# Self attention in one transformer stack: key tiles in pairs, single-bank row-maximum products, four direct row sums, output scaled on GpSimd

**Profiler page.** How to read it: one execution, slowest core, us unless ns; L and a number is a source line. 1 busy time by engine, 2 the same in 40 slices (tenths; PEclk the granted TensorE clock), 3 DMA queues, 4 the chain that set the end, 5 groups by cost and what they waited for, 6 DMA issues and landing times. The chain is left out here.

```text
span 4056.0 us, 51312 instructions
## 1 busy us (share of the span) xinstructions
PE 3742.9 (92%) x20224; PEld 2383.5 (59%) x20224; DVE 2445.6 (60%) x2825; ACT 1679.5 (41%) x2905; POOL 1798.6 (44%) x493
## 2 busy tenths in 40 slices
PE   7996999999999999999998589887899999968887
PEld 6883444444444444444442467665788888856665
DVE  5546777777777777777772465663643344236666
ACT  2111666666666666666665133333211111113343
POOL 0002788778877887778777021121100000003333
PEclk9995999999999999999999799998999999989999
DMA  5545002020201202020000311101201000031111
GB/s 202 217 187 117 19 14 60 22 63 22 55 19 36 49 14 61 22 63 15 19 14 11 116 42 42 62 31 52 81 26 37 21 21 21 11 127 40 50 56 42
DMA packets 115659, 221.06 MB, mean 55 GB/s; under 512 B 5725, under 2 KB 22109, under 8 KB 112402
## 3 DMA queue, kind: packets, MB, share of 16 engines
q1 hardware_dynamic: 110962, 209.59, 16.7%
q10 hardware_dynamic: 4512, 8.91, 0.6%
HBM read 134.08 MB, written 83.89 MB: 54 GB/s over the span
## 5 line engine op out<-in xcount | busy, mean ns | idle before, releaser
L715 DVE TENSOR_REDUCE b_part_max<-b_psum 128x1 f32<-128x1024 f32 x1024 | 1205.9, 1219 | 486.5 <-PE b_psum L606 486.0
L701 ACT ACTIVATE b_probs<-b_psum 128x512 f32<-128x512 f32 x2048 | 1115.2, 595 | 702.4 <-PE b_psum L622 694.6
L540 POOL TENSOR_TENSOR b_added<-b_added,b_probs 128x2048 f32<-128x2048 f32 x288 | 1327.1, 4608 | 138.3 <-ACT b_probs L701 101.8
L622 PE MATMUL b_psum<-b_q_stack,b_k_stack 98*128 98x512 f32 x2048 | 769.2, 448 | 21.0 <-ACT b_probs L701 21.0
L622 PEld LDWEIGHTS b_psum<-b_q_stack,b_k_stack 98*128 98x128 f32 x2048 | 344.7, 188 | 627.9 <-ACT b_probs L701 418.6
L606 PE MATMUL b_psum<-b_k_stack,b_q_stack 96*128 96x512 f32 x2048 | 591.8, 408 | 32.6 <-DMA b_k_stack<-k_hi_scratch 26.3
L632 PE MATMUL b_psum<-b_probs,b_v 128*32 128x512 f32 x4096 | 545.8, 605 | 0.0
L606 PEld LDWEIGHTS b_psum<-b_k_stack,b_q_stack 96*128 96x128 f32 x2048 | 389.4, 194 | 157.3 <-DVE b_part_max L715 42.5
L1597 ACT ACTIVATE m_relu<-m_psum,m_b 128x512 f32<-128x512 f32 x128 | 88.1, 688 | 544.7 <-PE m_psum L114 538.3
L540 POOL TENSOR_TENSOR b_added<-b_probs 128x2048 f32<-128x2048 f32 x32 | 146.9, 4590 | 285.1 <-ACT b_probs L701 285.1
L1510 POOL TENSOR_TENSOR m_rstd<-m_veps,minus_half 128x4 f32<-128x4 f32 x8 | 11.5, 1440 | 574.8 <-DVE m_veps L1625 574.8
(11 more groups left out here) (209 smaller groups left out, 5251.5 us busy)
## 6 DMA issues: line engine op xcount, KB each, us to landing
b_q_stack<-q_hi_scratch SPq DMA_DIRECT2D x64, 256.0 KB, 4.4
b_k_stack<-k_hi_scratch SPq DMA_DIRECT2D x16, 1024.0 KB, 12.9
a_xin<-x ACTq DMA_DIRECT2D x8, 1024.0 KB, 9.4
xn_scratch<-a_xn SPq DMA_DIRECT2D x8, 1024.0 KB, 6.1
q_hi_scratch<-a_qThi SPq DMA_DIRECT2D x8, 1024.0 KB, 4.0
q_lo_scratch<-a_qTlo SPq DMA_DIRECT2D x8, 1024.0 KB, 6.1
k_hi_scratch<-a_kThi SPq DMA_DIRECT2D x8, 1024.0 KB, 4.2
k_lo_scratch<-a_kTlo SPq DMA_DIRECT2D x8, 1024.0 KB, 8.8
```

Source lines behind the costliest of these rows:

```text
L540: pool.tensor_tensor(total, first_term, probs[g % PBUF][:], ALU.add).then_inc(adds, 1)
L622: pe.matmul(psum[:, SCORE_BANKS + n % SB, :], kst[place(s)[1]][:, h, kt * P:(kt + 1) * P], qst[s % QBUF][:, h, :], start=True, stop=True). ...
L701: act.activation(probs[g % PBUF][:, h, :], psum[:, SCORE_BANKS + n % SB, :], ACT.Exp, scale=SCALE).then_inc(exped, 1)
L715: dve.tensor_reduce(part_max[s % 2][:, u // PARTS, u % PARTS:u % PARTS + 1], psum[:, first:first + WIDE, :].rearrange("p b n -> p (b n)"), ...
```

**Timings so far.**

| what | before |
|---|---|
| runs, us | 4060.88 median (4057.78 to 4062.53) |
| profiled execution, us | 4057.84 |
| its span, us | 4056.0 |
| busy in the span: PE, DVE, ACT, POOL | 92%, 60%, 41%, 44% |
| mean granted TensorE clock | 0.966 |
| L540 adds on GpSimd | 320 |
| L639 direct-sum matmul instructions | 1280 |

**Task.**

```
q = _ln(q, g_sa, b_sa)
q = q + _mha(q, q, q, sa_wq, sa_wk, sa_wv, sa_wo)
# in _mha, for each head:
scores = einsum('bhqd,bhkd->bhqk', qh, kh) / sqrt(dh)
attn = softmax(scores, axis=-1)
o = einsum('bhqk,bhkd->bhqd', attn, vh)
```

**Change tried.** Two key tiles are taken together: per pair TensorE issues eight scores and eight units in the order `USUSUSUSUSUSSUSU`, then weighs both tiles of the pair before. A unit is now 512 keys on one bank, so there are 64 a step in place of 32, with three banks for units and three for scores. Tiles 6, 10, 13 and 15 are direct, and GpSimd adds twelve tiles (eleven additions). The output is multiplied on GpSimd, after the addition of tile 8. There are seven probability buffers. The turn of the maxima sits in the middle of the seventh pair.

```diff
-    QBUF, PBUF = 4, 6
-    WIDE = 2
-    PARTS = CHUNKS // WIDE
-    UNITS = TILES * GROUP * PARTS
+    QBUF, PBUF = 4, 7
+    UNITS = TILES * GROUP * CHUNKS
...
-    UB, SB = 2, 2
+    UB, SB = 3, 3
...
-    DIRECT = (6, 9, 11, 13, 15)
+    DIRECT = (6, 10, 13, 15)
...
-    TURN_AT = 12
-    EARLY = (KT - TURN_AT) * PER_KT
-    TURN_LAG = PER_KT
-    COPY_AT, SUM_AT, SPLIT_AT, SPREAD_AT, SCALE_AT = 1, 3, 4, 7, 10
+    PAIRS = KT // 2
+    ORDER = "USUSUSUSUSUSSUSU"
+    PER_PAIR = ORDER.count("U")
+    TURN_AT = 6
+    EARLY = (PAIRS - TURN_AT) * PER_PAIR
+    TURN_LAG = PER_PAIR // 2
+    COPY_AT, SUM_AT, SPLIT_AT, SPREAD_AT, SCALE_AFTER = 1, 1, 2, 4, 8
...
         def _(pool):
+            def scale_o(s):
+                pool.wait_ge(inv_steps, 3 * s + 3)
+                pool.wait_ge(o_copied, s + 1)
+                pool.tensor_tensor(o_sb[s % 2][:], o_sb[s % 2][:], inv[:], ALU.mult).then_inc(o_made, 1)
...
                     pool.tensor_tensor(total, first_term, probs[g % PBUF][:], ALU.add).then_inc(adds, 1)
+                    if kt == SCALE_AFTER and s > 0:
+                        scale_o(s - 1)
...
-                for w in range(WIDE):
-                    cols = slice((c * WIDE + w) * 512, (c * WIDE + w + 1) * 512)
-                    last = pe.matmul(psum[:, UNIT_BANKS + n % UB * WIDE + w, :], qst[s % QBUF][0:STACK, h, t * P:(t + 1) * P],
-                                     kst[b][0:STACK, h, cols], start=True, stop=True)
-                last.then_inc(unit_filled, 1)
+                pe.matmul(psum[:, UNIT_BANKS + n % UB, :], qst[s % QBUF][0:STACK, h, t * P:(t + 1) * P],
+                          kst[b][0:STACK, h, c * 512:(c + 1) * 512], start=True, stop=True).then_inc(unit_filled, 1)
...
-                for kt in range(KT):
-                    todo = units_in(s, kt)
-                    for h in range(GROUP):
-                        score(s, kt, h)
-                        if h == 1:
-                            for step, u in todo:
+                for j in range(PAIRS):
+                    scores = iter([(kt, h) for kt in (2 * j, 2 * j + 1) for h in range(GROUP)])
+                    units = iter(units_in(s, j))
+                    for i, what in enumerate(ORDER):
+                        if what == "S":
+                            score(s, *next(scores))
+                        else:
+                            for step, u in islice(units, 1):
                                 unit(step, u)
-                    if kt == TURN_AT and s + 1 < ALL_STEPS:
-                        turn(s + 1)
-                    if kt > 0:
-                        weigh(s, kt - 1)
+                        if j == TURN_AT and ORDER[:i + 1].count("U") == TURN_LAG and what == "U" and s + 1 < ALL_STEPS:
+                            turn(s + 1)
+                    if j > 0:
+                        weigh(s, 2 * j - 2)
+                        weigh(s, 2 * j - 1)
                     elif s > 0:
+                        weigh(s - 1, KT - 2)
                         weigh(s - 1, KT - 1)
...
-                dve.tensor_reduce(part_max[s % 2][:, u // PARTS, u % PARTS:u % PARTS + 1],
-                                  psum[:, first:first + WIDE, :].rearrange("p b n -> p (b n)"),
-                                  AX.X, ALU.max).then_inc(unit_emptied, 1)
+                dve.tensor_reduce(part_max[s % 2][:, u // CHUNKS, u % CHUNKS:u % CHUNKS + 1],
+                                  psum[:, UNIT_BANKS + n % UB, :], AX.X, ALU.max).then_inc(unit_emptied, 1)
...
-            def scale_o(s):
-                dve.wait_ge(inv_steps, 3 * s + 3)
-                dve.wait_ge(o_copied, s + 1)
-                dve.tensor_tensor(o_sb[s % 2][:], o_sb[s % 2][:], inv[:], ALU.mult).then_inc(o_made, 1)
```

More of the change, by code:

```diff
@@ L13 @@
 from contextlib import ExitStack
+from itertools import islice
 import concourse.bass as bass
@@ L443, in self_attention @@
     ALL_STEPS = STEPS * HEADS // GROUP
-    QBUF, PBUF = 4, 6
-    WIDE = 2
-    PARTS = CHUNKS // WIDE
-    UNITS = TILES * GROUP * PARTS
+    QBUF, PBUF = 4, 7
+    UNITS = TILES * GROUP * CHUNKS
     PER_STEP = UNITS + 1
-    PER_KT = UNITS // KT
-    UB, SB = 2, 2
-    UNIT_BANKS, SCORE_BANKS, O_BANK, L_BANK = 0, UB * WIDE, UB * WIDE + SB, UB * WIDE + SB + 1
-    DIRECT = (6, 9, 11, 13, 15)
+    UB, SB = 3, 3
+    UNIT_BANKS, SCORE_BANKS, O_BANK, L_BANK = 0, UB, UB + SB, UB + SB + 1
+    DIRECT = (6, 10, 13, 15)
     ADDED = [kt for kt in range(KT) if kt not in DIRECT]
     ADDS = len(ADDED) - 1
-    TURN_AT = 12
-    EARLY = (KT - TURN_AT) * PER_KT
-    TURN_LAG = PER_KT
-    COPY_AT, SUM_AT, SPLIT_AT, SPREAD_AT, SCALE_AT = 1, 3, 4, 7, 10
+    PAIRS = KT // 2
[5 more added lines that the diff above has]
+    COPY_AT, SUM_AT, SPLIT_AT, SPREAD_AT, SCALE_AFTER = 1, 1, 2, 4, 8
     BLOCKS = DH
@@ L477, in self_attention @@
         row_lo = [sb(f"row_lo{i}", [GROUP, CHUNK], F32R) for i in range(2)]
-        part_max = [sb(f"part_max{i}", [P, TILES * GROUP, PARTS]) for i in range(2)]
+        part_max = [sb(f"part_max{i}", [P, TILES * GROUP, CHUNKS]) for i in range(2)]
         neg_max = [sb(f"neg_max{i}", [P, TILES * GROUP]) for i in range(2)]
@@ L507, in past, with units_in @@
                 eng.wait_ge(sem, value)
[L509 to L513, removed]
+        def units_in(s, j):
+            first = EARLY + j * PER_PAIR
+            ahead, first = (1, first) if j < TURN_AT else (2, first - UNITS)
+            return [(s + ahead, u) for u in range(first, first + PER_PAIR)] if s + ahead < ALL_STEPS else []
         def number(s, u):
@@ L540, in _ @@
                     pool.tensor_tensor(total, first_term, probs[g % PBUF][:], ALU.add).then_inc(adds, 1)
+                    if kt == SCALE_AFTER and s > 0:
+                        scale_o(s - 1)
+            scale_o(ALL_STEPS - 1)
         @block.sync
@@ L602, in unit @@
                 past(pe, unit_emptied, n - UB + 1)
-                (t, h), c = divmod(u // PARTS, GROUP), u % PARTS
-                for w in range(WIDE):
-                    cols = slice((c * WIDE + w) * 512, (c * WIDE + w + 1) * 512)
-                    last = pe.matmul(psum[:, UNIT_BANKS + n % UB * WIDE + w, :], qst[s % QBUF][0:STACK, h, t * P:(t + 1) * P],
-                                     kst[b][0:STACK, h, cols], start=True, stop=True)
-                last.then_inc(unit_filled, 1)
+                (t, h), c = divmod(u // CHUNKS, GROUP), u % CHUNKS
+                pe.matmul(psum[:, UNIT_BANKS + n % UB, :], qst[s % QBUF][0:STACK, h, t * P:(t + 1) * P],
+                          kst[b][0:STACK, h, c * 512:(c + 1) * 512], start=True, stop=True).then_inc(unit_filled, 1)
             def turn(s):
@@ L614, in turn @@
                 for t in range(TILES):
-                    last = pe.transpose(psum[0:GROUP, UNIT_BANKS + n % UB * WIDE, t * P:(t + 1) * P],
+                    last = pe.transpose(psum[0:GROUP, UNIT_BANKS + n % UB, t * P:(t + 1) * P],
                                         neg_max[s % 2][:, t * GROUP:(t + 1) * GROUP], ident[:])
@@ L658, in _ @@
                 pe.wait_ge(rows_loaded[s % QBUF], 32 * (s // QBUF + 1))
-                for kt in range(KT):
-                    todo = units_in(s, kt)
-                    for h in range(GROUP):
-                        score(s, kt, h)
-                        if h == 1:
-                            for step, u in todo:
-                                unit(step, u)
-                    if kt == TURN_AT and s + 1 < ALL_STEPS:
-                        turn(s + 1)
-                    if kt > 0:
-                        weigh(s, kt - 1)
+                for j in range(PAIRS):
[6 more added lines that the diff above has]
+                            for step, u in islice(units, 1):
+                                unit(step, u)
+                        if j == TURN_AT and ORDER[:i + 1].count("U") == TURN_LAG and what == "U" and s + 1 < ALL_STEPS:
[3 more added lines that the diff above has]
+                        weigh(s, 2 * j - 1)
                     elif s > 0:
+                        weigh(s - 1, KT - 2)
                         weigh(s - 1, KT - 1)
-                    if kt == SUM_AT and s > 0:
+                    if j == SUM_AT and s > 0:
                         sum_added(s - 1)
+            weigh(ALL_STEPS - 1, KT - 2)
             weigh(ALL_STEPS - 1, KT - 1)
@@ L687, in copy_row @@
                 act.wait_ge(unit_filled, n + 1)
-                act.activation(row_hi[s % 2][:], psum[0:GROUP, UNIT_BANKS + n % UB * WIDE, :], ACT.Copy).then_inc(row_hi_made, 1)
+                act.activation(row_hi[s % 2][:], psum[0:GROUP, UNIT_BANKS + n % UB, :], ACT.Copy).then_inc(row_hi_made, 1)
             copy_row(0)
@@ L702, in _ @@
                                        ACT.Exp, scale=SCALE).then_inc(exped, 1)
-                        if kt == COPY_AT and h == 0 and s > 0:
+                        if kt == 2 * COPY_AT and h == 0 and s > 0:
                             copy_o(s - 1)
```

(34 more changed lines are left out.)

**Outcome.** The edit saved 2.5% of the run time.

The kernel takes 3955.6 us (median of four runs, 3953.13 to 3958.64) where before took 4059.33 beside it: a ratio of 0.9746, 95% interval 0.973 to 0.9761. That is 104 us less, where 55 were forecast; 3955.6 lies at the very lower end of the forecast range, 3955 to 4050. The profiled execution took 3953.24 us, its span is 3951.4 us.

A forecast was written before the change was run, and what follows sets the result against it. The prediction took TensorE, busy 99%, to bound self attention. From 4061 us it took 33 for a direct tile and 26 for the products, and added 4 for the first step: 4006 us, between 3955 and 4050.

The forecast's parts named there:

- TensorE bounds self attention, being busy 99%: Self attention: TensorE sets the pace, busy 99% of a stretch at full clock, against DVE 74%, ACT 62%, POOL 82%.
- The products give a net 0.8 us a step, 26 us: 128 score and unit products a step: three banks and alternation remove some waiting, net 0.8 us a step, 26 us.
- The first step's reductions cost 4 us more: First step: its 64 uncovered unit reductions add about 4 us.
- A direct tile less gives 33 us: Direct tiles in self attention: one fewer a step saves 1.04 us, 33 us over 32 steps.
- A burst keeps some stall, and the turn adds one: Bursts of sixteen products: ACT and VectorE cannot follow, unit reductions take about 0.65 us; the mid-pair turn adds a stall.
- GpSimd nearly full, not yet the bound: GpSimd per step: eleven additions of 4.61 us and a multiply of about 1.2, 52 us against 55.
- The multiply's move weighs little: Output multiply moved to GpSimd, about 1.2 us there; VectorE loses 2.68 us and gains about 3.
- The other side, each product 10% dearer: Slower case, chance 0.18: single banks make TensorE wait in turn for VectorE and ScalarE, 3.3 us more a step, 4133 us.

**Why the prediction had the direction and half of the gain.**

The main cause of the gain is the regrouping of the eight PSUM banks, three single banks for scores and three for units (now of 512 keys), with the alternating order of scores and units: of 104 us (4059.3 to 3955.6) it gives 66. The kernel before with only GpSimd's part of the change took 4031.6 us; with the single banks and the alternation as well, still weighing one tile at a time, 3965.6. The forecast of 4006 us had the direction; 3955.6 is at the edge of its range, because one term of its sum was a third of what came.

Point by point:

- *TensorE bounds self attention, being busy 99%.* This reading failed. A plain key tile (without a direct sum) before took 3.17 us because of a ring: two scores fill both score banks, the fourth score waits for the second exponential, the weighing comes behind it, and the next score behind that, 0.60 + 1.08 + 0.06 + 0.42 + 1.00 us. In the last step, which has no unit products, the tile took 3.16 us all the same. The waits sat inside records that count as busy. With three score banks and one tile weighed at a time, the fourth score waits for one exponential less, and the unit-free tile takes 2.69 us; a tile with units takes 3.08, most of it now TensorE's own work. So the limit by TensorE's work lay only about 0.1 us a tile below the ring, which over 16 tiles is most of the 1.78 us a step that banks and order gave. By the Trainium skill, Perfetto Trace Analysis, section Identifying the Most-Contended Engine, the busy share of matmuls is no good measure of how close TensorE is to its limit. The traces agree, 99% before and 98% in a kernel that is 2.5% faster. By the Trainium skill, Perfetto Trace Analysis, section Optimization Strategy, a gap that repeats on the engine that should be saturated can mean too little PSUM for the next tile. The trace agrees: 212 score loads waited about 0.3 us for an exponential inside their tile in 800 us of before.
- *The products give a net 0.8 us a step, 26 us.* This is the term that was mis-sized. Measured: banks and order 66 us, weighing by pairs 10, together 76. Here the prediction named the right wait, score loads for the exponential that empties a bank, but took it for a stall beside TensorE's work and not for what set the tile's length. The 337 waits and 172.5 us (in 800 us of before) that it went by also hold 105 us in which TensorE was weighing, so that figure could not give the size.
- *The first step's reductions cost 4 us more.* They did not: they end 2.2 us sooner (370.3 against 372.5 us), and the first sums are turned 6.4 us sooner.
- *A direct tile less gives 33 us.* Right in kind, too large: busy time of 1.04 us a tile overlaps its neighbours, and the step shrinks by 0.85 (57.34 to 56.49 us). Putting the fifth tile back into after cost 17 us; taking it out of before, with one buffer more, gave 22.
- *A burst keeps some stall, and the turn adds one.* Right. Inside the bursts unit loads waited 56 us for VectorE in 800 us and score loads 50 us for ScalarE; a unit reduction took 0.68 us, where 0.65 was estimated. The turn takes 1.74 us of a step against about 0.55 where one tile is weighed at a time.
- *GpSimd nearly full, not yet the bound.* Right in mid-stage (95%, additions of 4.585 us, multiply 1.28). In the last steps, without units, it is busy 96% and probably bounds.
- *The multiply's move weighs little.* Right: alone in before it gave 4 us, not clear of zero.
- *The other side, each product 10% dearer.* It did not come, but it was near. With one score bank fewer the kernel took 4178.0 us, 222 more, as from the third on every second score of a pair then waited 0.4 to 0.6 us for its bank.

A part that the prediction left out is the passage between products and weighings. An extra one per pair, with the last unit put between the two weighings, cost 72 us, 0.28 us each there and back. The kernel after makes eight fewer per step than before, yet that did not give 72 us: the longer burst makes units wait for VectorE, and the turn costs more, so weighing one tile at a time took only 10 us longer.

What stays open: the third score bank and the alternating order were not tried apart while one tile is weighed at a time, so their shares of the 66 us are not known, nor that of the smaller units. Shown are their sum, that the pair needs the bank, and that the bank alone shortens a tile without units from 3.16 to 2.69 us. The direct tile less and the seventh buffer, 22 us together, were not tried apart either. The 10 us of pairing stand on medians whose runs do not overlap (3953 to 3959 and 3965 to 3968), but the intervals of the two ratios do.

**What to carry to other kernels.**

Before trusting an engine's 99%, find a stretch of the same loop that lacks part of its work: if the period stays, something other than that work sets it. Here it was a ring through buffers, whose links could be added up from one tile of the timeline. Eight banks as single ones, three to each stream, with alternating order, were worth more here than larger reductions on pairs. And price a larger batch by what it saves in changes between kinds of work less what its longer burst costs the engines that read the banks; here the two nearly cancelled.

**What the runs showed of the hardware that was not expected.**

- TensorE's passage from products (98 or 96 rows, one bank each) to weighings (four 32-column outputs, two matmul instructions each) and back costs 0.28 us. Whether the operands' type or the column groups cause it was not tried.
- On VectorE the multiply of two 128x512 tiles took 0.69 us at its shortest and 2.66 us in the median. By the rows it waited for GpSimd's addition to end. In the 30 steps in which it began during an addition, 2.2 to 2.8 us into it, it ended 0.54 to 0.56 us after that addition did. The next addition, where it followed at once, took 4.82 to 4.86 us instead of 4.59. For the last two steps no addition was under way when it began, and it took 0.69 us; the one addition that began just behind it took 5.06. On GpSimd the multiply takes 1.28 us. Timeline of before, one multiply in mid-stage with the additions around it, and one in a gap between additions:

```profile
1165.73 4.59 POOL L540 TENSOR_TENSOR b_added<-b_added,b_probs 128x2048 f32<-128x2048 f32 x1
1168.21 2.66 DVE L746 TENSOR_TENSOR b_o<-b_o,b_inv 128x512 f32<-128x512 f32 x1
1170.46 4.83 POOL L540 TENSOR_TENSOR b_added<-b_added,b_probs 128x2048 f32<-128x2048 f32 x1
...
2181.03 0.69 DVE L746 TENSOR_TENSOR b_o<-b_o,b_inv 128x512 f32<-128x512 f32 x1
2181.09 5.06 POOL L540 TENSOR_TENSOR b_added<-b_added,b_probs 128x2048 f32<-128x2048 f32 x1
```

The Trainium skill, GPSIMD Engine Reference, section Specifications, names shared SBUF interfaces and contention with VectorE instructions that have two SBUF inputs; these durations agree. Unit reductions, which read PSUM, keep their 0.68 us beside GpSimd's additions.
